# Bias of five early steps added in SBUF by GpSimd and VectorE, and another order on ScalarE at the end

**Trace summary.** One profiled execution on the slowest core, in us unless ns is written; L12 is line 12 of the kernel. 1 busy time (PEld: TensorE's weight loads), 2 busy tenths in 40 slices (PEclk: granted clock), 3 DMA queues, 4 the chain that ended last, 5 costly groups with the idle time before them and its releaser, 6 DMA issues.

```text
span 327.3 us, 8113 instructions; the slowest of 8 cores (324.4 to 327.3 us)
## 1 busy us (share of the span) xinstructions
PE 305.8 (93%) x3416; PEld 157.7 (48%) x3416; DVE 212.4 (65%) x284; ACT 220.7 (67%) x328; POOL 179.5 (55%) x220
## 2 busy tenths in 40 slices
PE   7971799799999999999999999999899999999996
PEld 7820344354554555555555455554464444444443
DVE  0599699959989999999999999989730000000000
ACT  1032098789979789798986988965416656656655
POOL 4217188327999989999897998996500000000000
PEclk9655899999999999999999999999999999999999
DMA  6999999200202222022220220000005555555555
GB/s 150 295 333 319 329 312 340 84 2 0 66 3 66 68 64 65 6 67 66 66 64 5 66 66 3 4 3 2 2 34 197 211 203 193 213 207 193 208 210 193
DMA packets 17149, 40.73 MB, mean 124 GB/s; under 512 B 2256, under 2 KB 3288, under 8 KB 17112
## 3 DMA queue, kind: packets, MB, share of 16 engines
q1 hardware_dynamic: 16352, 39.77, 36.0%
q10 hardware_dynamic: 760, 0.44, 0.6%
HBM read 23.42 MB, written 16.78 MB: 123 GB/s over the span
## 4 chain that ended last, share of the span: by engine, by line
POOL 35%; PE 27%; DVE 16%; DMA 9%; ACT 4%; SPq 4%; issue 4%; DVEq 0%; ACTq 0%
POOL kv L514 14%; POOL xw L495 8%; DMA xw<-in_x 6%; POOL early L495 6%; PE prod L1108 5%; PE prod L1107 5%; PE prod L1112 5%; DVE stats L739 4%; DVE sigma L837 4%; SPq L404 4%; POOL kv L502 3%; POOL sig_kv L506 3%; PE blend L1107 3%; PE blend L1108 3%; PE blend L1112 3%
## 5 line engine op out<-in xcount | busy, mean ns | idle before, releaser
L647 ACT ACTIVATE sq<-kv 128x960 f32<-128x960 f32 (+1 forms) x65 | 64.0, 986 | 21.6 <-DVE kv L831 21.1
L837 DVE TENSOR_REDUCE sigma<-sq 128x64 f32<-128x960 f32 (+1 forms) x65 | 73.0, 1125 | 0.0
L514 POOL TENSOR_TENSOR kv<-kv,sig_kv 128x512 f32<-128x512 f32 x62 | 65.6, 1061 | 8.4 <-DVE sig_kv L844 8.4
L495 POOL TENSOR_TENSOR xw<-ys,xw 128x512 f16<-128x512 f32 (+1 forms) x41 | 47.1, 1150 | 22.5 <-ACT xw L617 14.9
L669 ACT ACTIVATE kv<-prod,shift,out_scale 128x512 f32<-128x512 f32 (+1 forms) x42 | 32.3, 772 | 21.3 <-PE prod L1112 21.3
L1026 PE MATMUL prod<-w_hi,xw 128*128 128x480 f16 x112 | 41.2, 367 | 0.6 <-POOL early L495 0.6
L1028 PE MATMUL prod<-w_hi,xw 128*128 128x480 f16 x112 | 41.0, 366 | 0.0
L1027 PE MATMUL prod<-w_lo,xw 128*128 128x480 f16 x112 | 41.0, 366 | 0.0
L831 DVE TENSOR_TENSOR kv<-prod,bias 128x960 f32<-128x960 f32 x31 | 35.1, 1131 | 0.5 <-PE prod L1028 0.4
L739 DVE BATCH_NORM_STATS2 stats<-xw 128x6 f32<-128x512 f32 x41 | 25.6, 681 | 11.8 <-DMA xw<-in_x 11.8
L611 ACT ACTIVATE ys<-xw,y_shift,y_scale 128x512 f32<-128x512 f32 x38 | 30.3, 801 | 0.0
(11 more groups left out here) (206 smaller groups left out, 573.0 us busy)
## 6 DMA issues: line engine op xcount, KB each, us to landing
out<-kv SPq DMA_DIRECT2D x63, 256.0 KB, 2.0
xw<-in_x SPq DMA_DIRECT2D x20, 512.0 KB, 18.5
early<-in_x SPq DMA_DIRECT2D x11, 512.0 KB, 3.7
kv<-in_x SPq DMA_DIRECT2D x10, 512.0 KB, 19.9
kv<-in_x SPq DMA_DIRECT2D x3, 256.0 KB, 8.9
early<-in_w_qkv SPq DMA_DIRECT2D x1, 384.0 KB, 7.1
early<-in_w_qkv ACTq DMA_DIRECT2D x1, 384.0 KB, 7.7
xw<-in_x SPq DMA_DIRECT2D x1, 256.0 KB, 21.6
```

Of the source, the lines that this page charges most:

```text
L495: nc.gpsimd.tensor_tensor(y_lo(u, a)[:, tok], ys[:, q % YS, tok], y_hi(u, a)[:, tok], ALU.subtract).then_inc(split_ready, 1)
L514: nc.gpsimd.tensor_tensor(v, v, sig_kv[:, s % SIGS, :, :, None].to_broadcast([P, GT, HEADS, D]), ALU.mult).then_inc(v_scaled, 1)
L647: nc.scalar.activation(squares_at(s).rearrange("p (t h j) -> p t h j", t=GT, j=J)[:, tiles, :, :], kv[:, s % KVS, tiles, :, 0:J], ACT.Squa ...
L837: dve.tensor_reduce(sigma[:, s % SIGS, tiles, :], squares_at(s).rearrange("p (t h j) -> p t h j", t=GT, j=J)[:, tiles, :, :], AX.X, ALU.ad ...
```

**Timings so far.**

| what | before |
|---|---|
| median of 3 runs | 328.32 us (327.99 to 328.43) |
| the profiled execution's own time | 329.02 us |
| span in the profile, slowest core | 327.3 us |
| spans of the 8 cores | 324.4 to 327.3 us |
| TensorE busy | 305.8 us (93%) |
| VectorE busy | 212.4 us (65%) |
| ScalarE busy | 220.7 us (67%) |
| GpSimd busy | 179.5 us (55%) |
| VectorE's addition to PSUM sums in the loop (L831), mean of 31 | 1131 ns |
| GpSimd's idle time before its first sigmas, at 79.11 us (L502) | 0.64 us |

**Computes.**

```python
x = x + conv(_gn(x))          # x: (8, 256, 128, 128), _gn: 32 groups, eps 1e-5
# conv, per sample, n = 16384 tokens, 16 heads of 16 channels:
qkv = einsum('bchw,oc->bhwo', x, w_qkv) + b_qkv
q, k, v = split(qkv.reshape(b, n, HEADS, -1), 3)
k = layernorm(k, kln_w, kln_b)     # over the 16 channels of a head, ddof=1
v = layernorm(v, vln_w, vln_b)
kv = einsum('bnhd,bnhe->bhde', k, v) / n
out = einsum('bnhd,bhde->bnhe', q, kv)
```

**Modification.** Steps numbered 6, 8, 11, 12 and 14 among the 16 early ones no longer take their bias from two matmuls in PSUM. GpSimd adds it to the sums kept in SBUF for 6 (in the early stage) and 11 (behind the three low halves of the prelude); VectorE does for 8, 12 and 14, at the beginning of steps 9, 15 and 19 of the loop. At the end of the loop ScalarE moves the last step out of PSUM before it squares step 62, and takes the roots of steps 60 and 61 after that square.

```diff
-BIASED_BY_POOL = {2: 3}
+BIASED_BY_POOL = {2: 3, 6: 7}
+BIASED_BEHIND_PRELUDE = (11,)
+BIASED_BY_VECTOR_AT = {8: 9, 12: 15, 14: 19}
+POOL_BIASES = list(BIASED_BY_POOL) + list(BIASED_BEHIND_PRELUDE)
...
             for q in range(len(WINDOW_JOBS), len(WINDOW_JOBS) + PRELUDE):
                 low(q)
+            for e in BIASED_BEHIND_PRELUDE:
+                bias_early(e)
...
                 if w == STEPS - 2:
-                    roots_of_two(w // 2 - 1)
+                    for tiles in LAST_TILES:
+                        move_last(tiles)
                 squares(w)
-                if w >= 2 and w % 2 == 0 and w < STEPS - 2:
+                if w >= 2 and w % 2 == 0:
                     roots_of_two(w // 2 - 1)
                 for q in jobs_at(w):
                     high(q)
-            for tiles in LAST_TILES:
-                move_last(tiles)
             for tiles in LAST_TILES:
                 squares(STEPS - 1, tiles)
...
-                if e in BIASED_BY_POOL:
-                    dve.wait_ge(early_biased, list(BIASED_BY_POOL).index(e) + 1)
+                if e in POOL_BIASES:
+                    dve.wait_ge(early_biased, POOL_BIASES.index(e) + 1)
+                elif e in BIASED_BY_VECTOR_AT:
+                    dve.wait_ge(early_biased_here, list(BIASED_BY_VECTOR_AT).index(e) + 1)
...
+            def bias_here(e):
+                wait_kept(dve, e)
+                heads = early_sums(e)
+                dve.tensor_tensor(heads, heads, bias[:, None, :].to_broadcast([P, GT, KV]),
+                                  ALU.add).then_inc(early_biased_here, 1)
             for w in range(STEPS - 1):
+                for e, step in BIASED_BY_VECTOR_AT.items():
+                    if w == step:
+                        bias_here(e)
                 add_bias(w)
...
-                bare = e in MOVED_BY_VECTOR or e in BIASED_BY_POOL
+                bare = e in MOVED_BY_VECTOR or e in POOL_BIASES or e in BIASED_BY_VECTOR_AT
```

More of the change, by code:

```diff
@@ L301, in build @@
         early_biased = sem("early_biased")
+        early_biased_here = sem("early_biased_here")
         projected = sem("projected")
```

**Outcome.** The kernel now needs 0.7% more time.

The kernel with the change takes 331.22 us as a median of 7 runs, against 328.43 us of the kernel before in 7 runs: 2.8 us more, a ratio of 1.007 with a 95% interval of 1.0043 to 1.0096. The profiled execution took 332.87 us with a span of 331.1 us. One of the 7 runs, of 376.98 us, in which four cores showed a granted clock of about 0.80, is left out of the ratio.

What follows compares the result with a forecast made beforehand. Input was taken to bound the kernel where early sums are made, GpSimd to pace the loop. Terms -0.4 + 0.2 + 0.6 + 0.3 = +0.7 us, rounded down a little, gave 328.9 us against 328.32 us; range 327.9 to 329.9 us.

Steps and rivals of the forecast that it cites:

- the price of an addition on VectorE: Steps 9, 15 and 19 of the loop: each VectorE addition costs about 1.1 us, like its addition from PSUM.
- The slack: In the loop, VectorE's waiting and early reciprocal hide 0.9 of 1.1 us at steps 15 and 19, 0.44 at 9.
- ahead of the loop: Between group mean and group square: step 14's two bias matmuls go, so all that follows moves up by 0.4 us.
- Step 11's addition: On GpSimd behind the prelude: estimated at 2.0 us, mostly in idle time, giving back about 0.2 us of the gain.
- the other four steps whose bias matmuls went: Where the early sums are made: they lose bias matmuls where nothing waits for TensorE; no gain was counted.
- the end: End of the loop: ScalarE gets free earlier, but square roots still wait for VectorE's sum; counted as nothing.
- The other side: VectorE's three additions hidden nowhere, or also holding up GpSimd's reads: 3.3 us added, 331.4 us; chance of slower 0.37.

**Why the prediction was wrong.**

The forecast was 328.9 us and no change; 331.22 us was measured, outside its range, and slower by 2.8 us.

**Main cause.** Three additions of VectorE, 960 elements a partition with both operands in SBUF, stop GpSimd, which sets the pace of the loop. Beside each of them GpSimd's multiplication that scales v took 1.97 us instead of 1.06 us, 0.91 us more, three times. With the bias operand moved to PSUM, and the additions otherwise as many, as large and in the same places, that scaling took 1.06 us beside them, the loop lost 1.20 us instead of 2.94 us (between GpSimd's first and tenth work on the sigmas), and the kernel took 329.36 us instead of 331.22 us. So 1.74 us of the 2.94 us are this stopping, and the rest is VectorE's lateness. With the three additions taken out the kernel took 328.91 us, and the loop lost nothing.

The Trainium skill, page "SBUF — State Buffer", section "Who interferes with whom", says that a VectorE instruction with two SBUF inputs contends with a GpSimd instruction that reads SBUF, and that one with at most one SBUF input, outside the two-port modes, does not. The traces agree on both: 1.97 us with two operands in SBUF, 1.06 us with one of them in PSUM.

**The step that failed: the price of an addition on VectorE.** The prediction took 1.1 us from an addition with one operand in PSUM and charged only what VectorE's lateness would do to the loop, 0.9 us in all: 0.6 us for the addition at step 9 and 0.15 us for each of those at steps 15 and 19. What the addition does to GpSimd's own instruction stood in its sum as nothing. The loop lost 2.94 us, 1.74 us of it by that. The row it took the price from, VectorE's addition of PSUM sums and bias, ran beside GpSimd without either being stretched, as here in the kernel before:

```profile
82.99 1.15 DVE L831 TENSOR_TENSOR kv<-prod,bias 128x960 f32<-128x960 f32 x1
```

```profile
83.27 1.06 POOL L514 TENSOR_TENSOR kv<-kv,sig_kv 128x512 f32<-128x512 f32 x1
```

The new addition differs from it in just the operand that matters. GpSimd works without a pause beside these additions, so what stops it moves what stands behind it.

**The slack was near, but not at step 19.** With the contention gone, the loop lost 1.20 us to lateness where 0.9 us was forecast. At step 9 GpSimd waited 1.21 us for VectorE's reciprocal instead of 0.67 us, 0.54 us more, where 0.6 us was forecast. Around steps 15 and 19 it lost 0.67 us where 0.3 us was forecast: on one core 0.11 us at step 15 and 0.53 us at step 19. The slack had been read from one pair of steps, in which VectorE waits 0.44 us for GpSimd and its reciprocal then ends 0.48 us early. At step 19 the first of the two is missing: in the kernel before, the reciprocal there starts without a wait and ends 0.50 us before GpSimd's scaling, so that about 0.6 us of the 1.1 us was left to be lost.

```profile
118.41 1.14 DVE L837 TENSOR_REDUCE sigma<-sq 128x64 f32<-128x960 f32 x1
119.58 0.55 DVE L844 RECIPROCAL sig_kv<-sig_kv 128x64 f32<-128x64 f32 x1
```

```profile
120.63 1.05 POOL L514 TENSOR_TENSOR kv<-kv,sig_kv 128x512 f32<-128x512 f32 x1
```

**Right: ahead of the loop.** Two bias matmuls stood between the group mean and the group square. Without them the scale of the second half came 3.15 us behind the start of its channel statistics instead of 3.55 us, the 0.4 us forecast. Step 11's addition, which GpSimd makes ahead of the loop, took 2.24 us, most of it former idle time, and gave 0.22 us of that back where about 0.2 us was forecast. That term was near with some luck: the addition had been put at 2.0 us, which is only 0.1 us more than the 1.89 us of idle time. For the other four steps whose bias matmuls went no gain shows: those statistics started at 61.3 to 64.2 us on the cores before, and at 61.3 to 63.3 us after.

**Right: the end.** The square roots of steps 60 and 61 start right behind the end of VectorE's sum whichever order ScalarE takes, 0.04 us behind it before and 0.03 us after on the same core. From GpSimd's tenth work on the sigmas to the last scaling of v, behind the loop, the time is 111.52 us before and after.

**The other side.** The prediction named the way it would come out slower: the additions hold up GpSimd's reads as well, 331.4 us. That is the mechanism that the runs showed. That its 3.3 us came so near the 2.94 us lost is partly chance, as it charged each addition whole and the measured loss is a sum of stopping and lateness. It had the mechanism as a rival and gave it no weight in the sum, though the operands of each addition stand in the diff.

**What to carry to other kernels.**

Price a moved instruction by a row with the same operands in the same memories, not only of the same shape; an addition of 1.15 us whose second operand moved from PSUM to SBUF cost the neighbour engine 0.91 us here. Before work is given to VectorE in a stage where GpSimd sets the pace, look for its operands: one matmul that puts a constant into PSUM gave back 1.74 us of the 2.94 us lost in the loop here. An engine with idle time is not free if what it does stops the engine without any.

**What the runs showed that was not expected.**

**A tiny instruction can be caught too.** On two of the eight cores in the profile after (1 and 5), a low half of GpSimd starts just before the deviation, which also has two operands in SBUF, one element a partition each. First GpSimd, then VectorE, then TensorE of core 5:

```profile
64.98 1.17 POOL L500 TENSOR_TENSOR xw<-ys,xw 128x512 f16<-128x512 f32 x1 [2.86 <-ACT xw L624]
```

```profile
65.16 1.00 DVE L756 SCALAR_TENSOR_TENSOR dev<-dev,chan 128x1 f32<-128x1 f32 x1
```

```profile
66.22 0.59 PE L1037 MATMUL small<-dev,tab 128*128 128x1 f32 x2 [0.25 <-DVE dev L756]
...
67.42 0.61 PE L1044 MATMUL prod<-w_lo,xw 128*128 128x480 f16 x1
```

The deviation took 1.00 us instead of 0.22 us, and ended when the low half did. The group square and the scale came later, and TensorE then ran its matmuls at 0.61 us instead of 0.36 us. The stages of core 5 show its clock:

```profile
62.00:64.00 2.00, 0.53 (x3) 0.06 (x1) 1.97 (x4) 1.43 (x2) 0.12 (x1) 1.00 0.00 0
64.00:66.00 2.00, 1.62 (x8) 0.73 (x8) 1.46 (x4) 0.87 (x2) 1.02 (x1) 1.00 0.00 0
66.00:68.00 2.00, 1.78 (x6) 1.01 (x7) 0.90 (x4) 1.16 (x3) 0.15 (x1) 0.51 0.00 0
68.00:70.00 2.00, 2.00 (x8) 0.77 (x6) 0.75 (x2) 0.61 (x2) 0.00 (x0) 0.64 0.00 0
70.00:72.00 2.00, 2.00 (x12) 0.98 (x10) 0.42 (x1) 2.00 (x4) 0.00 (x0) 1.00 0.00 0
```

The clock fell to 0.51 of full speed, its lower level of 1.2 GHz, after TensorE had waited 1.82 us for the channel statistics and, soon after, 0.25 us more for the deviation. Core 0 was busy no longer in 62 to 64 us (0.47 us), had no second wait, and kept 1.00. So the wait for the statistics alone does not explain the lowered clock; the second wait sets cores 1 and 5 apart, but it was not tried by itself. Cores 1 and 5 reached GpSimd's first work on the sigmas 16.87 and 16.80 us behind the start of the channel statistics, where the median of the cores is 14.73 us, and were the slowest two of that execution. The other six cores, without this, show the full loss in the loop, so it is not the main cause. Why those two cores met and how often it happens was not tried.

**Where TensorE held up the loop too, no loss shows.** On the chip where TensorE's clock was lowered in the loop and the kernel before took 344.01 us, the three additions alone made no difference that can be told (0.9997, interval 0.9958 to 1.0035, so that a loss of up to 1.2 us stays possible), although GpSimd's scaling beside them was stretched to 1.99 us there as well. That the price of the additions hangs on which engine sets the pace is the likely reading, but was only argued.
